# First pair's values from unsplit weights, first scores ahead of the keys, output and query weights exchanged

**Profile.** How to read it: one execution, slowest core, us unless ns; L and a number is a source line. 1 busy time by engine, 2 the same in 40 slices (tenths; PEclk the granted TensorE clock), 3 DMA queues, 4 the chain that set the end, 5 groups by cost and what they waited for, 6 DMA issues and landing times.

```text
span 255.2 us, 4865 instructions; the slowest of 8 cores (252.8 to 255.2 us)
## 1 busy us (share of the span) xinstructions
PE 243.4 (95%) x1696; PEld 210.1 (82%) x1696; DVE 179.7 (70%) x385; ACT 146.9 (58%) x391; POOL 123.4 (48%) x140
## 2 busy tenths in 40 slices
PE   8599999899899999999999999999999999999994
PEld 6367769679797888998888888988898888888893
DVE  1495769875779998459784767677676868676776
ACT  3489898673899997262474535353535445353422
POOL 1479688781031131736789653534445353535202
PEclk9999999999999999999999999999999999999999
DMA  5971331000502000220334334242323333230002
GB/s 133 294 256 22 146 123 46 0 3 0 186 3 64 0 4 1 64 62 17 109 90 150 88 106 121 68 123 68 121 68 117 92 95 118 68 124 2 0 3 82
DMA packets 7799, 20.66 MB, mean 81 GB/s; under 512 B 864, under 2 KB 1632, under 8 KB 7520
## 3 DMA queue, kind: packets, MB, share of 16 engines
q1 hardware_dynamic: 7488, 20.09, 25.4%
q10 hardware_dynamic: 288, 0.26, 0.3%
HBM read 19.83 MB, written 0.52 MB: 80 GB/s over the span
## 4 chain that ended last, share of the span: by engine, by line
PE 85%; DVE 7%; DMA 3%; issue 1%; ACT 1%; DVEq 0%; SPq 0%; ACTq 0%
PE banks L68 23%; PE banks L70 22%; PE banks L69 22%; DMA attn_w_raw<-in_attn_keys 3%; PE banks L753 3%; PE banks L772 3%; PE banks L738 3%; PE banks L335 2%; PE banks L462 2%; PE banks L478 1%; DVE x_normed L201 1%; PE banks L488 1%; DVE f_g L674 1%; DVE block L1198 1%; PE banks L895 1%
## 5 line engine op out<-in xcount | busy, mean ns | idle before, releaser
L1157 POOL TENSOR_TENSOR w_low<-w_raw,w_high 128x768 fp32r<-128x768 f32 x29 | 53.7, 1853 | 52.0 <-ACT w_high L1120 52.0
L1135 ACT ACTIVATE gu_high<-gu 128x512 fp32r<-128x512 f32 (+1 forms) x35 | 21.5, 618 | 68.9 <-PE banks L70 63.3
L1198 DVE SCALAR_TENSOR_TENSOR block<-banks,combine,block 128x256 f32<-128x256 f32 x130 | 54.0, 478 | 1.7 <-PE banks L70 1.7
L70 PE MATMUL banks<-hT_low,w_high 128*128 128x512 f32 (+1 forms) x144 | 54.9, 381 | 0.0
L69 PE MATMUL banks<-hT_high,w_low 128*128 128x512 f32 (+1 forms) x144 | 54.7, 380 | 0.0
L68 PE MATMUL banks<-hT_high,w_high 128*128 128x512 f32 (+1 forms) x144 | 54.4, 378 | 0.1
L1167 DVE TENSOR_TENSOR gu<-silu,banks 128x512 f32<-128x512 f32 x34 | 23.4, 687 | 37.1 <-ACT silu L1127 37.0
L68 PE MATMUL banks<-w_high,gu_high 128*128 128x256 f32 x136 | 38.1, 280 | 0.5 <-DVE block L1198 0.5
L69 PE MATMUL banks<-w_high,gu_low 128*128 128x256 f32 x136 | 37.8, 278 | 0.0
L70 PE MATMUL banks<-w_low,gu_high 128*128 128x256 f32 x136 | 37.8, 278 | 0.0
L70 PEld LDWEIGHTS banks<-hT_low,w_high 128*128 128x128 f32 x144 | 27.1, 188 | 4.8
(11 more groups left out here) (154 smaller groups left out, 476.9 us busy)
## 6 DMA issues: line engine op xcount, KB each, us to landing
w_raw<-in_experts SPq DMA_DIRECT2D x34, 384.0 KB, 3.1
attn_w_raw<-in_attn_w SPq DMA_DIRECT2D x2, 1024.0 KB, 5.0
attn_w_raw<-in_attn_keys SPq DMA_DIRECT2D x4, 256.0 KB, 9.0
attn_w_raw<-in_attn_values SPq DMA_DIRECT2D x2, 512.0 KB, 10.3
constants_b<-in_pack_b SPq DMA_DIRECT2D x1, 607.0 KB, 11.3
ctx<-in_ctx SPq DMA_DIRECT2D x2, 256.0 KB, 9.4
block<-in_piece_b SPq DMA_DIRECT2D x1, 256.0 KB, 3.4
block<-in_piece_x SPq DMA_DIRECT2D x1, 256.0 KB, 8.1
```

What stands on the lines that cost most here:

```text
L70: return pe.matmul(out, ah, bl, start=False, stop=last)
L1135: act.activation(self.gh[:, e % 2, t], self.gu[:, e % 2, t], ACT.Copy).then_inc(s["hi_done"], 1)
L1157: pool.tensor_tensor(self.wl[:, r, :], self.raw[:, e % RAW, :], self.wh[:, r, :].bitcast(F32), ALU.subtract)\
L1198: dve.scalar_tensor_tensor(xb, self.outputs(e, b), self.router.comb[:, b, e:e + 1], xb, ALU.mult, ALU.add)\
```

**Starting point.**

- time, median of 3 runs: 257.65 us (257.16 to 275.62)
- the profiled execution: 257.11 us, span 255.2 us on core 5
- spans of the eight cores: 252.8 to 255.2 us
- TensorE busy: 243.4 us (95%)
- VectorE, ScalarE, GpSimd busy: 179.7, 146.9, 123.4 us (70%, 58%, 48%)
- granted TensorE clock in every tenth of the span: 0.9 or more of full speed
- the chain that ended last: TensorE 85%, VectorE 7%, DMA 3%

**Computes.**

```python
x = x + tanh(g_xattn[0]) * blockwise_attention(layernorm(x), ctx, ctx)     # 8 heads of 32, blocks of 128
x = x + tanh(g_ffn[0])   * relu_ffn(layernorm(x))                          # 256 -> 64 (x16 hidden) -> 256
x = x + tanh(g_xattn[1]) * cross_attention(layernorm(x), ctx)              # 16 heads of 64; k, v = split(ctx @ w_kv)
x = x + tanh(g_ffn[1])   * routed_experts(layernorm(x))                    # 32 experts, 8 chosen, and 2 shared
```

**Modification.** The first pair's values are computed in float32 from the raw weights and the raw context; the split of the first pair's context goes away, and its buffers hold one pair. The raw weights of the values must now stay until unit 8 is made, and the second load of either place waits for the units that read the first. The query weights are loaded ahead of the output weights. The first loads, and the lists of all engines, are put in another order, the scores of batch 0 ahead of the first key unit among it.

```diff
     def load(self, sp, c):
         self.await_split(sp, c - 2)
-        if c == 2:
-            sp.wait_ge(self.projection_ready, QUARTERS)
+        sp.wait_ge(self.projection_ready, QUARTERS if c == self.QUERY else 2 * QUARTERS)
...
     def fill(self, pe, i):
...
+        if kind == "V" and p == 0:
+            pe.wait_ge(k.ctxT_loaded[n // 2], 16)
+            pe.wait_ge(w.half_loaded[w.VALUE][n % 2], 16)
+            raw = w.raw[:, w.VALUE].rearrange("p (q k n) -> p q k n", q=QUARTERS, k=K2)
+            for kk in range(K2):
+                ins = pe.matmul(bank.rearrange("p (q t) -> p q t", q=2), k.ctxT(0)[:, kk, n // 2, :],
+                                raw[:, n % 2 * 2:n % 2 * 2 + 2, kk, :], start=kk == 0, stop=kk == K2 - 1)
+            ins.then_inc(self.ready, 1)
+            return
...
         def _(sp):
-            k.load_piece(sp, 'b1')
             k.load_piece(sp, 'x0')
             k.load_piece(sp, 'ctxT0')
+            k.load_piece(sp, 'b1')
             w.load_keys(sp, 0)
             k.load_piece(sp, 'x23')
             w.load_keys(sp, 1)
             k.load_piece(sp, 'ctxT23')
-            k.load_context(sp, 0)
-            w.load_half(sp, 1, 0)
             w.load_keys(sp, 2)
             k.load_context(sp, 1)
-            w.load_half(sp, 1, 1)
             w.load_keys(sp, 3)
             k.load_more_constants(sp)
+            w.load_half(sp, 1, 0)
+            k.load_context(sp, 0)
+            w.load_half(sp, 1, 1)
+            w.load(sp, 2)
             w.load(sp, 3)
-            w.load(sp, 2)
-            ex.load(sp, 2)
             ex.load(sp, 1)
             ex.load(sp, 0)
             ex.load(sp, 3)
+            ex.load(sp, 2)
...
         def _(act):
-            w.context_high(act, 0)
             a0.mask_keys(act, 0)
+            k.tanh_gates(act)
+            a0.mask_keys(act, 1)
             w.high(act, 0, 0)
-            a0.mask_keys(act, 1)
...
             k.warm_up(pe, 7)
             a0.transposed(pe, 0)
-            k.warm_up(pe, 1)
+            k.warm_up(pe, 2)
+            a0.scores(pe, 0, 0)
+            a0.scores(pe, 0, 1)
+            a0.transposed(pe, 1)
             proj.fill(pe, 0)
-            a0.scores(pe, 0, 0)
-            a0.transposed(pe, 1)
-            a0.scores(pe, 0, 1)
+            a0.scores(pe, 1, 0)
             proj.fill(pe, 1)
+            a0.scores(pe, 1, 1)
             a0.transposed(pe, 2)
             a0.transposed(pe, 3)
-            a0.scores(pe, 1, 0)
+            proj.fill(pe, 2)
             a0.transposed_probs(pe, 0, 0)
             a0.transposed_probs(pe, 0, 1)
-            proj.fill(pe, 2)
+            proj.fill(pe, 3)
             a0.values(pe, 0)
```

More of the change, by code:

```diff
@@ L214, in __init__ @@
         self.allocate_chunks((self.QUERY, self.OUT), sb)
-        self.ch, self.cl = (sb(n, [P, NP, K2, 2, P], F32R) for n in ("ctxT_high", "ctxT_low"))
+        self.ch, self.cl = (sb(n, [P, K2, 2, P], F32R) for n in ("ctxT_high", "ctxT_low"))
         self.loaded = [sem(f"attn_w_loaded{i}") for i in range(2)]
@@ L271, in context_high @@
             act.wait_ge(self.k.ctxT_loaded[b], 16)
-        act.activation(self.ch[:, p], self.k.ctxT(p), ACT.Copy).then_inc(self.ctx_high_done, 1)
+        act.activation(self.ch[:], self.k.ctxT(p), ACT.Copy).then_inc(self.ctx_high_done, 1)
     def context_low(self, pool, p):
-        pool.wait_ge(self.ctx_high_done, p + 1)
-        pool.tensor_tensor(self.cl[:, p], self.k.ctxT(p), self.ch[:, p].bitcast(F32), ALU.subtract)\
+        pool.wait_ge(self.ctx_high_done, 1)
+        pool.tensor_tensor(self.cl[:], self.k.ctxT(p), self.ch[:].bitcast(F32), ALU.subtract)\
             .then_inc(self.ctx_low_done, 1)
@@ L341, in fill @@
             if kind == "K":
-                pe.wait_ge(w.ctx_low_done, p + 1)
-                moving = [t[:, p].rearrange("p k b t -> p k (b t)") for t in (w.ch, w.cl)]
+                pe.wait_ge(w.ctx_low_done, 1)
+                moving = [t[:].rearrange("p k b t -> p k (b t)") for t in (w.ch, w.cl)]
             else:
@@ L357, in fill @@
             for kk in range(K2):
-                ins = three_passes(pe, bank.rearrange("p (q t) -> p q t", q=2), w.ch[:, p, kk, n // 2, :],
-                                   w.cl[:, p, kk, n // 2, :], wh[:, pair, kk, :], wl[:, pair, kk, :],
+                ins = three_passes(pe, bank.rearrange("p (q t) -> p q t", q=2), w.ch[:, kk, n // 2, :],
+                                   w.cl[:, kk, n // 2, :], wh[:, pair, kk, :], wl[:, pair, kk, :],
                                    kk == 0, kk == K2 - 1)
@@ L1338, in _ @@
             a0.mask_keys_pool(pool, 2)
-            w.context_low(pool, 0)
+            k.gate_biases(pool)
+            a0.mask_keys_pool(pool, 3)
+            w.context_low(pool, 1)
+            w.low(pool, 0, 1)
             w.low(pool, 1, 0)
[L1341 to L1351, removed]
             w.low(pool, 0, 2)
@@ L1355, in _ @@
             w.low(pool, 0, 5)
+            w.low(pool, 1, 1)
+            w.low(pool, 0, 6)
+            w.low(pool, 1, 2)
+            norm1.inverse_deviation(pool, 0)
+            w.low(pool, 0, 7)
+            w.low(pool, 1, 3)
+            ffn.add_bias(pool, 0)
             norm1.inverse_deviation(pool, 1)
-            w.low(pool, 0, 6)
-            w.low(pool, 0, 7)
+            w.low(pool, 1, 4)
+            ffn.add_bias(pool, 1)
+            w.low(pool, 1, 5)
             ffn.hidden_biases(pool)
[L1360 to L1363, removed]
             norm1.inverse_deviation(pool, 2)
-            ffn.add_bias(pool, 1)
+            w.low(pool, 1, 6)
+            w.low(pool, 1, 7)
             w.low(pool, 2, 0)
-            ffn.add_bias(pool, 2)
-            w.low(pool, 3, 2)
-            norm1.inverse_deviation(pool, 3)
             w.low(pool, 2, 1)
             w.low(pool, 2, 2)
+            norm1.inverse_deviation(pool, 3)
+            w.low(pool, 3, 0)
             w.low(pool, 2, 3)
+            ffn.add_bias(pool, 2)
+            w.low(pool, 3, 1)
             w.low(pool, 2, 4)
+            norm2.inverse_deviation(pool, 0)
+            w.low(pool, 3, 2)
             w.low(pool, 2, 5)
             w.low(pool, 2, 6)
+            w.low(pool, 2, 7)
+            ffn.add_bias(pool, 3)
+            norm2.inverse_deviation(pool, 1)
             w.low(pool, 3, 3)
-            norm2.inverse_deviation(pool, 0)
             w.low(pool, 3, 4)
             w.low(pool, 3, 5)
-            w.low(pool, 2, 7)
+            w.low(pool, 3, 6)
+            w.low(pool, 3, 7)
             a1.add_bias(pool, 0)
[L1382 to L1385, removed]
             ex.weights_low_third(pool, 0, 0)
@@ L1389, in _ @@
             ex.weights_low_third(pool, 0, 2)
+            ex.weights_low_third(pool, 1, 0)
+            ex.weights_low_third(pool, 1, 1)
+            ex.weights_low_third(pool, 1, 2)
             a1.add_bias(pool, 2)
+            ex.weights_low_third(pool, 2, 0)
             norm3.inverse_deviation(pool, 0)
             router.low(pool, 0)
-            ex.weights_low_third(pool, 1, 0)
-            ex.weights_low_third(pool, 1, 1)
+            ex.weights_low_third(pool, 2, 1)
+            a1.add_bias(pool, 3)
+            ex.weights_low_third(pool, 2, 2)
             norm3.inverse_deviation(pool, 1)
-            a1.add_bias(pool, 3)
-            ex.weights_low_third(pool, 1, 2)
-            ex.weights_low_third(pool, 2, 0)
+            ex.weights_low_third(pool, 3, 0)
+            ex.weights_low_third(pool, 3, 1)
             norm3.inverse_deviation(pool, 2)
-            ex.weights_low_third(pool, 2, 1)
             router.low(pool, 1)
-            ex.weights_low_third(pool, 2, 2)
+            ex.weights_low_third(pool, 3, 2)
             norm3.inverse_deviation(pool, 3)
-            ex.weights_low_third(pool, 3, 0)
             router.low(pool, 2)
-            ex.hidden_low(pool, 0)
-            ex.weights_low_third(pool, 3, 1)
-            ex.weights_low_third(pool, 3, 2)
             ex.weights_low_third(pool, 4, 0)
@@ L1411, in _ @@
             ex.weights_low_third(pool, 4, 2)
+            ex.hidden_low(pool, 0)
             ex.hidden_low(pool, 1)
+            ex.weights_low(pool, 5)
             ex.hidden_low(pool, 2)
-            ex.weights_low(pool, 5)
             ex.hidden_low(pool, 3)
@@ L1429, in _ @@
             norm0.apply(dve, 0)
+            a0.queries(dve, 0)
             norm0.moments(dve, 1)
-            a0.queries(dve, 0)
+            a0.maxima(dve, 0, 0)
             norm0.apply(dve, 1)
+            a0.queries(dve, 1)
+            a0.maxima(dve, 0, 1)
             norm0.moments(dve, 2)
             norm0.moments(dve, 3)
-            a0.maxima(dve, 0, 0)
-            a0.maxima(dve, 0, 1)
+            a0.maxima(dve, 1, 0)
             norm0.apply(dve, 2)
             norm0.apply(dve, 3)
-            a0.queries(dve, 1)
+            a0.maxima(dve, 1, 1)
             a0.queries(dve, 2)
+            proj.copy(dve, False, 1)
             a0.queries(dve, 3)
+            a0.copy_probs(dve, False, 0, 0)
```

(192 more changed lines are left out.)

5 lines of the change are left out of this document (1 added, 4 removed).

**Estimate beforehand.** TensorE was taken as the busiest engine, nearly always at work in the first quarter of the kernel, where the change acts. The terms -1.3 - 1.5 + 1.4 = -1.4 us gave some 256.2 us, range 253.6 to 258.8.

**Effect.** The edit cost 0.61% of the run time.

The changed kernel takes 258.88 us (median of 6 runs, 258.30 to 259.53) against 257.64 us for the kernel before in the same measurement. The ratio is 1.0061, with a 95% interval of 1.0044 to 1.0077, so it is about 1.6 us slower (the two medians are 1.24 us apart). The time lies just above the predicted range, which ended at 258.8 us. Runs in which part of the chip was clocked lower (such as the 275.62 us of the kernel before) are left out of every ratio.

What follows compares the result with a forecast made beforehand.

Steps and rivals of the forecast that it cites:

- The values cost 1.4 us: First pair of values: unsplit, a unit takes 1.73 us instead of 1.38; four units add 1.4 us to TensorE.
- Scores fill a hole of 2.55 us in front of the keys: -1.3 us: Start: two score products of 0.63 us fill TensorE's wait for the first quarter of the keys, 1.3 us off the path.
- The chain starts earlier, so later waits close: -1.5 us: Batch 0's softmax starts over 3 us earlier; holes of 0.35 and 0.79 us before later stages, with small ones, give 1.5 us.
- Later stages are only reordered: no gain: Stages after the first quarter of the kernel: full of products that the change only reorders, so no gain.
- What ScalarE and GpSimd save is beside the path: First pair's context: what ScalarE and GpSimd save by not splitting it lies beside the path.
- The late context of the first pair: First probabilities-times-context product waits 1.5 to 2 us for its context; holes stay, values are dearer: 259 us.

**Why the prediction was wrong.**

It forecast 256.2 us (253.6 to 258.8) from -1.3 us at the start, -1.5 us from waits that would close and +1.4 us for the values. Measured were 258.88 us, 1.6 us more than before by the ratio. The two gains failed: of both only 0.3 us came.

The main cause of the longer time is the dearer first-pair values. Unsplit, a unit takes 1.72 us of TensorE instead of 1.38 us, and all four lie on the chain. With their products cut to the old price (a fifth of those values left out) and all else as changed, the ratio to the kernel before went from 1.0061 to 1.0021 (0.9996 to 1.0047), about 1.0 us; the same cut, in the changed kernel with one stretch of TensorE's and VectorE's lists put back, gave 0.41%, 1.0 us. Adding their price alone to the kernel before made that 0.23% slower (0.10 to 0.36%), 0.6 us. So 0.6 to 1.0 of the 1.6 us is theirs.

- *The values cost 1.4 us.* This term was right in TensorE's time. On the path it measured 1.0 us in the changed lists and 0.6 us in the old, since the chain behind the first two units turns to softmax. The Trainium skill, "FP8 and Floating Point Precision", section "TensorE Precision Notes", counts four passes for true float32. The trace is near that: two products of 512 columns take 1.72 us, 0.86 us each, against 0.23 us for a one-pass product, 3.7 times as much.
- *Scores fill a hole of 2.55 us in front of the keys: -1.3 us.* This step failed first. The hole stood on the page of the slowest core; on the others the wait for the keys was 0.56 us, 0.29 us, or none, with the keys at work from 7.1 to 8.4 us. After the change TensorE waits 0.92 us for batch 1's norm (1.23 us on one core) and starts the keys at 9.5 to 10.6 us on all eight cores. Up to the point where batch 0's output is turned back the changed order has done one key unit and one score product more, 2.30 us of work, and is there 1.98 us later on the mean of the cores: 0.3 us ahead, and 0.28 of it is the earlier first transposes. By this count the core with the late keys gained 2.4 us; the others lie between a loss of 1.1 and a gain of 1.0 us, with nothing on their mean. With the keys put ahead of batch 1's transposes they started 1.3 us earlier and the kernel was no faster (259.23 us): TensorE's waits there stayed at 1.0 us, half of them now for the queries of batch 1. VectorE's work on batch 1 set the pace, not the key transfer.
- *The chain starts earlier, so later waits close: -1.5 us.* Failed. Only 1.14 of the 1.5 us stood on measured waits, of 0.35 and 0.79 us. These measured 0.42 and 0.65 us on the mean of the cores, and one of 0.55 us came before the last output is turned back. In all, TensorE's waits between batch 1's output and the queries grew from 1.89 to 2.64 us. The scores of batch 0 did start 2.2 us earlier (7.72 instead of 9.89 us on the mean), yet its output was turned back 1.98 us later, behind more products. What the start had put ahead was a unit of products that had filled the chain's waits later; that reading of the order was argued, not tested alone. With cheap values the changed kernel is 0.4 us ahead of the old one when batch 1's output is turned back (20.74 against 19.77 + 1.38 us from the first transposes, as it has done one unit more) and 1.2 us behind at the queries (44.11 against 42.94).
- *Later stages are only reordered: no gain.* Nearly right. There is a loss of 0.28 us: with the first router product moved back, VectorE's routing reaches the gate of expert 1 too late, and TensorE stops at the up product of expert 3 on all eight cores. With that product put back alone the stop went (16.63 us for three experts instead of 16.86) and the kernel was no faster (259.30 us), as the experts then started later.
- *What ScalarE and GpSimd save is beside the path.* No run shows it on the path.
- *The late context of the first pair was named as the strongest way to a slower kernel, with 259 us.* The time came near by luck. Its other two parts happened, the waits that do not close and the dearer values, but its mechanism didn't: the first product with that context starts at 19.98 us on core 2, and on no core does it wait.

What stays open is the rest, 0.6 to 1.0 us. The growth of the waits by 0.75 us shows where the new lists lose it, between the first pair's values and the queries: new are 0.55 us for ScalarE's copy of the last output, 0.43 us for its copy of the second feed-forward input and 0.35 us for a feed-forward sum of VectorE, while older waits shrank. Which place of the lists causes them isn't shown. Putting back the norm (261.49 us) or one stretch of TensorE's and VectorE's lists (260.93 us) made it worse, and the new stretch in the kernel before cost 1.76%; no single place of the lists could be priced alone. In the profiled execution the last store of the output also lands 0.5 us later, which no run explains.

**What to carry to other kernels.**

Look at a wait on all cores before it goes into a sum: a landing that is late on the slowest core of one execution may be on time on the other seven, and an order that cures it then gives them nothing. A product on the busiest engine that sits in the chain is paid for in good part (here 0.6 to 1.0 of 1.4 us), while no run here shows a gain from what it spares on engines beside the path. Lists for several engines that were ordered together are one object: moving part of one list prices the misfit, so a suspected cost is better tested by making it cheaper or dearer where it stands.

**What the runs showed that was not expected.**

In the expert stage a core takes one of two steps between one-pass products of 512 columns and keeps it: 0.2288 or 0.2309 us (0.1157 or 0.1177 for 256 columns), with the granted clock at 1.00 in both. Two down products of the same form on core 0 and on core 2 of the changed kernel, one expert apart (two answers of the timeline):

```profile
204.96 0.28 PE L68 MATMUL banks<-w_high,gu_high 128*128 128x256 f32 x1
...
209.09 0.28 PE L68 MATMUL banks<-w_high,gu_high 128*128 128x256 f32 x1
...
206.53 0.28 PE L69 MATMUL banks<-w_high,gu_low 128*128 128x256 f32 x1
...
210.71 0.28 PE L69 MATMUL banks<-w_high,gu_low 128*128 128x256 f32 x1
```

An expert takes 4.13 us on the one and 4.18 us on the other, 1.3 us over the stage. Of 80 cores in ten traces 24 had the longer step: 2 of 8 in the changed kernel, none in the kernel before, but 3 and 6 in the two variants of the kernel before that keep all of its expert lists (with a stretch of the new lists, and with the dearer values alone). TensorE's stop at expert 3 is not its cause, as the step came without the stop. What is, no run shows.
